# Re-ordering the per-batch extras of a 16-head attention stage: where turned rows, queries, keys and values are made

### What does this kernel compute?

```python
q = (src @ Wq + bq).reshape(B, T, N_HEAD, HEAD_DIM)
k = (src @ Wk + bk).reshape(B, T, N_HEAD, HEAD_DIM)
v = (src @ Wv + bv).reshape(B, T, N_HEAD, HEAD_DIM)
scores = jnp.einsum('bqhd,bkhd->bhqk', q, k) * scale
probs = jax.nn.softmax(scores, axis=-1)
attn = jnp.einsum('bhqk,bkhd->bqhd', probs, v).reshape(B, T, D_MODEL)
attn = attn @ Wo + bo
x = _layer_norm(src + attn, ln1_g, ln1_b)
```

### What was edited?

The numbers in brackets are (group of heads within the batch, step within the group). All eight steps of the first group come before the second's.

```diff
             if b + 1 < B:
-                ahead = {(0, 1): "xT", (0, 3): "Q", (0, 4): "K", (1, 0): "V"}
+                ahead = {(0, 3): "xT", (0, 5): "Q", (1, 0): "K", (1, 2): "V"}
                 if (g, i) in ahead:
                     at.append((ahead[g, i], b + 1, 0))
             if b > 0:
-                behind = {(0, 5): ("BT", 0), (0, 7): ("BT", 1), (1, 1): ("AT", 0), (1, 3): ("AT", 1),
-                          (1, 4): ("WO", 0), (1, 6): ("WO", 1)}
+                behind = {(0, 3): ("BT", 0), (0, 5): ("BT", 1), (0, 6): ("AT", 0), (0, 7): ("AT", 1),
+                          (1, 0): ("WO", 0), (1, 2): ("WO", 1)}
...
                 turn_maxima(n)
-                if n % G == 1 and n // G + 1 < B:
+                if n % G == 2 and n // G + 1 < B:
                     turn_pieces(n // G + 1)
```

### What does the profiler show before the change?

The page is one execution under the profiler, slowest core; times in us unless marked ns, Lnnn a source line. Parts: engine busy times, 40 slices in busy tenths (PEclk is TensorE's granted clock), DMA queues, the critical chain, the costliest instruction groups (busy, mean ns, idle before and its releaser), DMA issues.

```text
span 831.7 us, 15733 instructions
## 1 busy us (share of the span) xinstructions
PE 696.5 (84%) x5688; PEld 419.7 (50%) x5688; DVE 580.2 (70%) x1338; ACT 489.8 (59%) x1071; POOL 389.3 (47%) x419
## 2 busy tenths in 40 slices
PE   4998997399659999699999989998999898189990
PEld 2766765299636777343434333333334233078880
DVE  3578777133246674879898989999998993537772
ACT  1644443123115555179888878988797888056660
POOL 4455776600168746250535338250824234317774
PEclk9999898599969999679999999999999999689996
DMA  4899000177310002021212013020313020267750
GB/s 166 332 423 397 14 23 25 38 201 227 100 32 28 14 7 52 7 58 21 65 14 58 15 39 91 19 59 15 109 21 59 13 65 19 70 214 237 236 154 21
DMA packets 82157, 78.11 MB, mean 94 GB/s; under 512 B 54805, under 2 KB 72334, under 8 KB 79648
## 3 DMA queue, kind: packets, MB, share of 16 engines
q1 hardware_dynamic: 76992, 66.22, 26.9%
q0 software_dynamic: 4800, 9.82, 3.5%
q10 hardware_dynamic: 288, 1.06, 0.4%
HBM read 33.95 MB, written 31.68 MB: 79 GB/s over the span
## 4 chain that ended last, share of the span: by engine, by line
PE 46%; DVE 25%; issue 12%; POOL 7%; ACT 7%; DMA 2%; POOLq 0%; SPq 0%; DVEq 0%; ACTq 0%
DVE qrows L1116 16%; PE psum L982 7%; PE psum L389 6%; PE psum L366 6%; ACT shared L1069 5%; PE psum L968 4%; PE psum L802 4%; PE psum L814 3%; POOL out L1540 3%; PE psum L376 3%; PE psum L321 2%; PE psum L1005 1%; PE psum L353 1%; PE psum L957 1%; PE psum L1010 1%
## 5 line engine op out<-in xcount | busy, mean ns | idle before, releaser
L1116 DVE TENSOR_REDUCE qrows<-psum 128x2 f16<-128x1024 f32 x256 | 297.0, 1221 | 23.2 <-PE psum L957 21.9
L1069 ACT ACTIVATE shared<-psum 128x512 f32<-128x512 f32 x512 | 268.7, 603 | 53.1 <-PE psum L968 49.5
L982 PE MATMUL psum<-shared,vh 128*32 128x256 f32 x2048 | 160.7, 392 | 0.0
L968 PE MATMUL psum<-qs,ks 32*128 32x512 f16 x512 | 142.0, 390 | 3.5 <-ACT shared L1069 3.3
L957 PE MATMUL psum<-ks,qs 32*128 32x512 f16 x512 | 102.3, 400 | 11.5 <-DVE qrows L1116 10.9
L968 PEld LDWEIGHTS psum<-qs,ks 32*128 32x128 f16 x512 | 40.6, 91 | 113.1 <-ACT shared L1069 75.4
L483 ACT ACTIVATE pr<-psum,nmax 128x512 f32<-128x512 f32 x64 | 44.0, 687 | 79.5 <-DVE nmax L583 78.2
L389 PEld LDWEIGHTS psum<-vv,pr 128*128 128x128 f32 x512 | 65.4, 194 | 16.3 <-issue 14.4
L1287 POOL TENSOR_TENSOR qT<-qT,r_all 128x512 f32<-128x512 f32 x7 | 8.9, 1269 | 131.7 <-ACT qT L1075 131.7
L389 PE MATMUL psum<-vv,pr 128*128 128x128 f32 x512 | 70.2, 281 | 0.0
L982 PEld LDWEIGHTS psum<-shared,vh 128*32 128x32 f32 x2048 | 42.2, 108 | 51.7 <-issue 35.2
(11 more groups left out here) (231 smaller groups left out, 1253.4 us busy)
## 6 DMA issues: line engine op xcount, KB each, us to landing
shared<-experts SPq DMA_DIRECT2D x35, 578.0 KB, 4.8
slots<-rg SPq DMA_DIRECT2D x17, 1040.0 KB, 26.8
rg<-slots SPq DMA_DIRECT2D x19, 260.0 KB, 3.3
x_rows<-x SPq DMA_DIRECT2D x8, 256.0 KB, 2.7
slots<-rg SPq DMA_DIRECT2D x2, 1024.0 KB, 6.1
rg<-slots SPq DMA_DIRECT2D x16, 128.0 KB, 2.2
expert_rows<-yo SPq DMA_DIRECT2D x16, 128.0 KB, 4.0
slots<-x_rows,slot_all POOLq DMA_INDIRECT x64, 2.2
```

Source lines behind the costliest of these rows:

```text
L968: nc.tensor.matmul(x, ks[rows, n // G % 2, n % G, c, :], qs2[rows, n % 2, :], start=True, stop=True).then_inc(s["t_full"], 1)
L982: ins = nc.tensor.matmul(MIX[32 * j:32 * j + 32, part], vh[:, n // G % 2, at:at + 32], ptm[:, m % 4, j, part], start=(n % 2 == 0 and c == ...
L1069: ins = nc.scalar.activation(ptm[:, m % 4, k % 4, :], x, ACT.Exp, scale=SCALE_H)
L1116: return nc.vector.tensor_reduce(qrows[:, n // G % 2, n % G, t, 32 * j + 24:32 * j + 57:32], pair, AX, ALU.max, negate=True)
```

### How fast was the old version?

| | |
|---|---|
| median time | 837.59 us |
| the profiled execution | 833.52 us, span 831.7 us |
| TensorE matmul busy | 696.5 us (84%) |
| VectorE busy | 580.2 us (70%) |
| ScalarE busy | 489.8 us (59%) |
| 345 to 700 us, VectorE / ScalarE / TensorE busy | 319.61 / 295.78 / 328.69 us |
| granted clock in 345 to 700 us | 0.97 |

### What was predicted before the run?

The prediction took VectorE to set the pace in the heads stage, with 23.2 us idle over seven batch changes, 3.3 us each. With 1.5 to 1.8 us remaining per change, 7 times 1.6 = 11 us are saved: 827 us, range 820 to 835.

### Faster or slower?

Change in run time: -0.4%.

The changed kernel takes 834.52 us (median of 20 runs, 833.13 to 836.97), the kernel before in the same comparison 838.13 us (20 runs, 834.21 to 840.62). The ratio is 0.996, 95% interval 0.995 to 0.997: a gain of 3.6 us, under the forecast of 11, and close to the upper end of the stated range.

The account below looks back on a forecast made before the run.

Parts of the forecast that it names:

- VectorE sets the pace of the stage: Heads stage: VectorE reduces all scores in 256 pieces, back to back one per 1.14 us, and so sets the pace.
- Its idle time of 23.2 us, seven batch changes at 3.3 us, falls by 11 us: VectorE's idle time before score reduces, at batch changes: 1.5 to 1.8 of 3.3 us remain each, 7 times 1.6 saved.
- TensorE needs 2.8 us in a step with queries and an output turned back, and half of each gap stays: Such steps at batch changes: TensorE 1.0 + 1.16 + 0.66 us against VectorE's 2.0; score buffers hide about one piece.
- The rival by which each change would lose 0.5 us: Batch changes: extras crowd into eight steps, TensorE becomes the limit, 0.5 us more per change, 841 us; chance of slower 0.08.
- Both halves of the change were needed: Batch changes: keys leave the doubled mixing (1.72 us gap), and projections go beside VectorE's four extras; no separate sizes.
- The later DMA transposes cost nothing: Transposes of queries and keys come later, but their first reader is some nine steps on, over 10 us.
- the change adds and removes no instruction: Whole change: it only re-orders work, with no instruction added or removed; no size of its own.

### Why the forecast gain came to a third

**The main cause.** The re-ordering gave VectorE back about what was forecast, and two new waits for GpSimd took more than half of it away. ScalarE's key sums (sums of products for the router, four instructions at step 27 of a batch's 32) wait for the last product of GpSimd's chain. Before the change that product was ready 3.6 us early. The change makes the keys four steps later in the batch, and the chain that starts with them still takes GpSimd 24.9 us, while the sums keep their step: from GpSimd's start on the keys to the sums' turn there were 28.5 us, and now there are 23.3. The 3.6 us of slack became a wait of 1.7 us in batch 3, and one of 1.4 us in batch 5. In both GpSimd also issues eight indirect DMAs within that chain. All engines stall: VectorE idled 2.74 and 1.68 us there and 1.2 us more in the steps behind, 5.6 us in all. Two edits that have nothing else in common take the wait away. With the sums four steps later in those batches the changed kernel takes 827.97 us, and with three other instructions of GpSimd moved behind the product 828.50 us, in place of 834.52. So the two waits cost 6.0 to 6.5 us, and without them the change gains 8.7 to 9.7 us over the kernel before as measured beside each. The heads stage shows it in the profiles: 345.4 us with the waits, 339.8 and 340.9 without, 347.8 before the change. Put on the kernel before, where nothing waited, the later sums gave no gain but a loss (841.29 us against 837.65).

**VectorE sets the pace of the stage: held in the main.** With the sums later, VectorE's gaps before reduces, additions and reciprocals came to 13.9 us in place of 23.2, and of these 9.3 us less, 8.0 came off the stage.

**Its idle time of 23.2 us, seven batch changes at 3.3 us, falls by 11 us: nearly right in sum, not in its parts.** After the change it idled 13.4 us before the reduces, 3.9 before the additions and 1.6 before the reciprocals, 18.9 us. Less the 5.6 us of the stall, 13.3 us are left, so 9.9 us came back. But the 23.2 us weren't seven equal parts. Six changes held 2.69 us each and now hold 1.23, which is 8.8 us. The first batch, which has no last batch to finish, held 5.4 us, with the longest gap of all, 2.36 us, where the prediction took 1.72 us for the longest; it now holds 3.9. That last 1.5 us is luck, as it hangs on when TensorE's clock rises after the stage's start: before the change the first batch's projections of queries and keys ran at a granted clock of 0.50 to 0.68 and took 2.08 us each, where they take 1.16 at full clock, and in the changed kernel's profile the clock had risen when they came. With GpSimd's order moved the queries there took 2.06 us again, and the first batch held 5.4 us again. The two largest gaps of the first batch, in the kernel before:

```profile
362.36 1.23 DVE L1116 TENSOR_REDUCE qrows<-psum 128x2 f16<-128x1024 f32 x1 [1.47 <-PE psum L957]
365.94 4.62 DVE L1116 TENSOR_REDUCE qrows<-psum 128x2 f16<-128x1024 f32 x4 [2.36 <-PE psum L957]
```

**TensorE needs 2.8 us in a step with queries and an output turned back, and half of each gap stays: the direction held.** A batch change has four gaps of 0.26, 0.32, 0.27 and 0.38 us left, 1.23 us, where 1.5 to 1.8 were forecast. The step with queries and an output turned back took TensorE 2.4 us (its scores start at 489.89 us, the next step's at 492.31) and not 2.8, so crowding cost less than feared. The rival by which each change would lose 0.5 us is refuted.

**Both halves of the change were needed: held.** With late sums in all, so that nothing waits for GpSimd, the kernel with the next batch's extras moved alone took 836.10 us, with the last batch's alone 833.22, with both 827.97. In the profiles the stage was 1.7, 2.5 and 8.5 us shorter than in the kernel before with late sums: together they give more than one by one. With the first half alone gaps of 0.68 and 1.04 us stood at keys and values, where VectorE had no extra work; with the second half alone 0.92 of the 1.72 us behind the keys were left.

**The later DMA transposes cost nothing: held.** With the queue's old order the changed kernel took 834.74 us.

**The step that failed: "the change adds and removes no instruction", and then a sum over VectorE and TensorE alone.** The only reader of the later keys that was looked at was the DMA queue. GpSimd reads them too, and everything that it does later in the batch stands behind them in its order. The two times that were needed stood in the trace of the kernel before: the product's end at 520.69 and the sums' start at 524.25. Four steps of 1.14 us each are 4.6 us (an estimate from VectorE's pace), and they alone are more than the slack of 3.6 us. The Trainium skill, "PSUM — Partial Sum Buffer", section "Engine vs sequencer instructions", says that ScalarE's, VectorE's and GpSimd's queues are strictly first in, first out. The trace agrees: ScalarE started no exponential during the 1.69 us that it waited for GpSimd.

Not explained by the change: in the profiled execution of the changed kernel the last block of mixing matmuls ran at a lower granted clock, and VectorE then waited 3.88 us where it waited 2.50 before. With GpSimd's order moved, or the DMA queue's put back, it was 2.5 us again. With late sums it was 3.2 us in the changed kernel, 3.7 in the kernel before, and 4.6 with either half alone. So it doesn't take the change to lengthen this wait; what does stays open.

### What carries over to other kernels?

In a software pipeline an engine at 40% of its time can still hold a chain with a deadline. When work is moved later in such a chain, or the others are made faster, measure the slack at every hand-over (end of the producer against start of the reader) and compare it with how much nearer to each other the edit brings the chain's start and its reader (here 3.6 us against 5.2). Take both times from one profile, as two profiles needn't start a stage at the same time. A stall can come far from the edit, in the only batches where the chain is longest. If it comes, instructions that nobody waits for yet can go behind the one that somebody waits for: three moved so took 6.0 us off here.

### What did the runs show of the hardware?

A wait of under 2 us of one engine cost more than itself, and TensorE's clock fell behind it. Stretches of the changed kernel (us, busy of each engine, granted clock, DMA):

```profile
500.00:523.00 23.00, 20.75 (x234) 7.01 (x232) 22.56 (x27) 19.26 (x42) 19.34 (x19) 1.00 0.55 110
523.00:530.00 7.00, 5.89 (x45) 1.24 (x45) 3.61 (x4) 5.26 (x14) 0.00 (x0) 0.52 0.01 2
530.00:560.00 30.00, 29.34 (x316) 12.70 (x312) 28.41 (x36) 26.23 (x53) 17.53 (x17) 1.00 0.22 49
```

TensorE's matmuls had been idle for 2.32 us before 524.11, and the granted clock of the stretch from 523 to 530 us is 0.52, close to the lower of the two levels, 1.2 GHz. In that stretch the eight mixing matmuls take 1.08 us where they take 0.64 at full clock, and a step 1.55 us (526.34 to 527.89) instead of 1.14:

```profile
524.11 0.60 PE L968 MATMUL psum<-qs,ks 32*128 32x512 f16 x1 [2.32 <-ACT shared L1069]
524.64 1.08 PE L982 MATMUL psum<-shared,vh 128*32 128x256 f32 x8
```

The Trainium skill, "TensorE: Matmul & The Clock Gate", Part 1, describes this as a gate that activity releases, between 1.2 and 2.4 GHz; the two durations, 1.08 and 0.64 us, agree in kind. For 1.69 us of ScalarE's waiting VectorE so lost 3.4 us (2.74 + 0.32 + 0.33). The last two terms stand in the slow steps; how much of the first is the slow clock and how much the refilling of the pipeline wasn't separated. At 615 us, behind a gap of 2.15 us in TensorE's matmuls, the next mixing block ran at full clock (0.64 us at 614.25), the one at 615.21 took 0.89 us, and the scores at 616.03 took 0.60 us where they take 0.39 at full clock.
